# Transposes of the attention probabilities issued ahead of the next block's query products on TensorE

## What was changed

In every unit the four transposes of the probabilities, with their waits, now stand ahead of the query product and its waits, behind the values and the routing. No instruction is added or left out, and no other engine's order is touched.

```diff
@@ tensor, step(k, par), in unit s @@
-                n, p2, i, there = piece(k, par, s)
-                if there:
-                    if i == 0:
-                        pe.wait_ge(s_ll, k + 2)
-                    at_least(pe, s_q, n)
-                    query(pe, psQ, p2, i)
-
                 n, p2, u, there = unit(k, par, s + 1)
                 if there:
                     pe.wait_ge(s_pn, n + 1)
@@
                     for c in range(4):
                         last = pe.transpose(psT[:, c * P:c * P + P], pn[u % 2][:, c, :], t["ident"][:, :])
                     last.then_inc(s_T, 1)
+
+                n, p2, i, there = piece(k, par, s)
+                if there:
+                    if i == 0:
+                        pe.wait_ge(s_ll, k + 2)
+                    at_least(pe, s_q, n)
+                    query(pe, psQ, p2, i)
+
                 if s == 0 and front:
```

## The computation

```python
x = layer_norm(x, ln_m_g, ln_m_b)            # context, 64 rows per sequence
lat = layer_norm(latents, ln_l_g, ln_l_b)    # the tokens, 64 rows
q = lat @ Wq
kv_input = jnp.concatenate([x, lat], axis=1) # 128 keys per sequence
kv = kv_input @ Wkv
k, v = jnp.split(kv, 2, axis=-1)
q, k, v = (split_heads(q), split_heads(k), split_heads(v))   # 16 heads of 64
dots = jnp.einsum('bhid,bhjd->bhij', q, k) * scale
attn = jax.nn.softmax(dots, axis=-1)
out = jnp.einsum('bhij,bhjd->bhid', attn, v)
return out.transpose(0, 2, 1, 3).reshape(b, m, heads * dim_head) @ Wout
```

## Baseline

| | |
|---|---|
| median of 3 runs | 972.96 us |
| the profiled execution's own time, and its span | 974.67 us, 972.2 us |
| TensorE (PE) busy | 887.5 us, 91% |
| VectorE (DVE) busy | 711.6 us, 73% |
| ScalarE (ACT) busy | 629.7 us, 65% |
| GpSimd (POOL) busy | 459.3 us, 47% |
| chain that ended last | PE 45%, issue 18%, POOL 14%, ACT 11%, DVE 10% |

### Profiler output for the unedited kernel

One profiled execution on the slowest core, in us unless ns is written; L12 is line 12 of the kernel. 1 busy time (PEld: TensorE's weight loads), 2 busy tenths in 40 slices (PEclk: granted clock), 3 DMA queues, 4 the chain that ended last, 5 costly groups with the idle time before them and its releaser, 6 DMA issues.

```text
span 972.2 us, 19677 instructions
## 1 busy us (share of the span) xinstructions
PE 887.5 (91%) x5992; PEld 748.7 (77%) x5992; DVE 711.6 (73%) x1734; ACT 629.7 (65%) x1825; POOL 459.3 (47%) x535
## 2 busy tenths in 40 slices
PE   6898998999999999999989999999799959999980
PEld 4566665788888888888877888887699959987870
DVE  3878898776677767777778888879786636875664
ACT  6877888677777777777766767776355525542225
POOL 1001103553435434443435664535277757777774
PEclk9989999999999999999999999999999979999995
DMA  9732300000000000000000150001667748862214
GB/s 286 264 149 97 119 1 12 12 9 4 13 12 12 6 5 11 11 11 2 12 12 12 31 169 25 24 28 34 183 169 215 212 133 219 218 171 51 55 49 114
DMA packets 86918, 77.07 MB, mean 79 GB/s; under 512 B 8768, under 2 KB 76736, under 8 KB 85952
## 3 DMA queue, kind: packets, MB, share of 16 engines
q1 hardware_dynamic: 78656, 59.43, 20.5%
q0 software_dynamic: 8192, 16.79, 6.4%
HBM read 38.44 MB, written 35.65 MB: 76 GB/s over the span
## 4 chain that ended last, share of the span: by engine, by line
PE 45%; issue 18%; POOL 14%; ACT 11%; DVE 10%; DMA 1%; DVEq 0%; ACTq 0%; POOLq 0%; SPq 0%
PE PA L1077 8%; PE PZ L1085 7%; POOL xs_rows L624 6%; PE PB L934 6%; PE PU L1049 6%; POOL got L630 4%; PE PB L1111 4%; ACT probs L1298 3%; PE PA L1200 2%; PE PZ L1200 2%; PE PU L1214 2%; DVE nmx L1698 2%; PE PB L1189 1%; PE PZ L1168 1%; POOL pnorm L1460 1%
## 5 line engine op out<-in xcount | busy, mean ns | idle before, releaser
L1298 ACT ACTIVATE probs<-PA,nmx 128x128 f32<-128x128 f32 x512 | 181.1, 367 | 134.1 <-DVE nmx L1698 133.9
L1460 POOL TENSOR_TENSOR pnorm<-probs,rec 128x512 f32<-128x512 f32 x90 | 94.5, 1050 | 186.1 <-DVE rec L1737 185.9
L630 POOL DMA_INDIRECT got<-y_rows,rows x128 | 128.2, 1002 | 45.7 <-issue 37.8
L624 POOL DMA_INDIRECT xs_rows<-xall,rows x128 | 127.4, 995 | 43.7 <-issue 36.7
L934 PE MATMUL PB<-lat_hi,m_parts 128*128 128x256 f32 x492 | 138.7, 344 | 4.0 <-DVE lat_lo L1686 3.8
L1077 PE MATMUL PA<-kvT,qT 128*128 128x128 f32 x1024 | 134.8, 275 | 0.0
L1085 PE MATMUL PZ<-pT,kvtok 128*128 128x512 f32 x256 | 131.9, 597 | 1.4 <-DVE pT L1717 1.2
L1717 DVE COPY pT<-PB 128x512 f32<-128x512 f32 x128 | 88.1, 688 | 55.4 <-PE PB L1111 54.9
L1077 PEld LDWEIGHTS PA<-kvT,qT 128*128 128x128 f32 x1024 | 125.2, 191 | 0.7 <-issue 0.7
L1049 PE MATMUL PU<-oT_hi,n_parts 128*128 128x256 f32 x512 | 122.6, 303 | 1.2 <-DVE oT_lo L1704 1.0
L934 PEld LDWEIGHTS PB<-lat_hi,m_parts 128*128 128x128 f32 x492 | 84.3, 189 | 32.1 <-issue 21.5
(11 more groups left out here) (256 smaller groups left out, 2029.7 us busy)
## 6 DMA issues: line engine op xcount, KB each, us to landing
xs_rows<-zero_rows SPq DMA_DIRECT2D x24, 512.0 KB, 5.4
xj<-xs_rows SPq DMA_DIRECT2D x48, 256.0 KB, 3.9
y_rows<-yj SPq DMA_DIRECT2D x48, 256.0 KB, 2.5
xin<-in_x_dram SPq DMA_DIRECT2D x8, 256.0 KB, 3.6
raw<-in_ctx_dram SPq DMA_DIRECT2D x32, 64.0 KB, 2.3
raw<-xall SPq DMA_DIRECT2D x32, 64.0 KB, 2.1
xs_rows<-xall,rows POOLq DMA_INDIRECT x128
w<-in_L_ffn_gate_w_dram SPq DMA_DIRECT2D x2, 1024.0 KB, 6.7
```

What stands on the lines that cost most here:

```text
L624: pl.indirect_dma_start(xs_rows[g][:, :], bass.IndirectOffsetOnAxis(ap=rows[:, k, i:i + 1], axis=0), xall[:, i, :], None).then_inc(s_sc[g] ...
L630: pl.indirect_dma_start(got[:, i % GT * TOPK + k, :], None, y_rows[:, :], bass.IndirectOffsetOnAxis(ap=rows[:, k, i:i + 1], axis=0)).then_ ...
L1298: act.activation(pr[u % 2][:, c, :], psS[u % 2][:, c * P:c * P + P], ACT.Exp, bias=nmx[u % 2][:, c:c + 1], accum_out=sm[u % 2][:, c:c + 1] ...
L1460: pl.tensor_tensor(pn[u % 2][:, :, :], pr[u % 2][:, :, :], rec[u % 2][:, :].rearrange("p (c o) -> p c o", o=1).broadcast_to([P, 4, P]), AL ...
```

## Expected

The prediction took TensorE to bound the kernel: 972.96 us, less 3 for waits hidden, plus 7 for waits exposed, summed to 977 us. It predicted 976.5 us, with a range of 968 to 985 us.

## Timing with the edit

Change in run time: -0.9%.

| | before | after |
|---|---|---|
| median of 4 runs | 973.55 us (970.83 to 974.86) | 963.49 us (963.35 to 965.17) |
| the profiled execution's own time, and its span | 974.67 us, 972.2 us | 963.36 us, 960.9 us |
| VectorE's wait for the transposes in the attention | 54.9 us, 84 times | 9.8 us, 27 times |

The ratio is 0.991, with a 95% interval of 0.9887 to 0.9933: faster by about 10 us, where slower by 3 was forecast.

What follows compares the result with a forecast made beforehand.

Steps and rivals of the forecast that it cites:

- TensorE is the bound, so only waits move: Where the change acts, TensorE is busy 98.92 of 100 us; no work is removed, so only its waits can move.
- The transposes fill the wait for the latents: Unit whose query product waits for the latents: transposes run meanwhile, 6 us at most, half counted, 3 us won.
- The transposes lose the query product as their cover: Three or four of a block's eight units fall short by some 0.3 us, half paid: 7 us over about 14 blocks.
- The strongest way to the other side: VectorE's copy and later work come sooner, 4 to 5 us stay hidden: 968.5 us; chance 0.22 (over 0.3% faster).

## Looking back

### Why the prediction was wrong

The main cause of the outcome is that VectorE waited for the transposes of the probabilities. Its copy of them stands in its program in front of the routing, the reciprocal of the next unit's probabilities and the next row maximum, and the trace shows these only after it. It lost 54.9 us in 84 such waits before and 9.8 us in 27 after. With the transposes 0.72 us earlier all of that work came 0.72 us earlier wherever it had been held, and so did the probabilities. Holding the copy back alone, with TensorE's new order kept, took the kernel from 963.49 to 979.08 us. In the profiled executions the change gives 10.63 us from block 1 on (5.36 in blocks 1 to 9, 5.27 behind them) and costs 2.96 us in block 0.

- *TensorE is the bound, so only waits move.* Right: in the stretch from 300 to 400 us it was busy for 98.92 us and then for all 100, and no work was added or left out.
- *The transposes fill the wait for the latents, of which half is given back: 3 us.* Right for this effect by itself: with the transposes first in that one unit only, the kernel took 969.71 us against 973.07, 1.90 us less in blocks 1 to 9 and 1.03 us less after them. In a block near 365 us that unit won 0.44 us and the next gave 0.18 back. In the whole change it is not a term of its own: with that unit left in the old order and all others in the new one, 9.50 of the 10.63 us stayed, since the latents came sooner by themselves.
- *The transposes lose the query product as their cover and would wait in three or four units of each block, 7 us in all, since the probabilities don't come sooner.* This is the step that failed. The sum set the end of the probabilities' multiplication (`pnorm`) in the old trace, 401.15, against the new start of the transposes, 400.83, as if the old end stood fast. But it hung on the transposes of the unit before through VectorE's queue. At the same place of the new trace `pnorm` ends 0.46 us after the start of the value product, not 1.18 us, and the transposes follow without waiting. In blocks 1 to 9 they start within 0.10 us of the end of `pnorm` in 7 of 72 units. With the copy held they do so in 40 of 72, those blocks take 4.57 us more than before, and the time is 979.08 us, near the forecast 976.5: the forecast priced a kernel in which VectorE isn't released. That the two lie so near is partly luck, for block 0 adds 3.26 us there that the sum didn't have, block 10 adds 2.73, and the blocks behind it take 2.95 us less than before.
- *The strongest way to the other side: the copy comes sooner, VectorE's later work with it, 968.5 us.* This is what happened; it was named and given too little weight, and its price was 5 us short. It counted the wait for the latents alone. It left out that TensorE also waits for VectorE where the routing is counted: three waits of 1.37, 0.67 and 1.47 us before were 0.66, none and 0.76 us after, and the three units around them took 15.75 us before, 13.63 after, and 15.82 with the copy held. From block 11 on VectorE does the normalisation too, and there the change took 5.16 us off; with the copy held 2.95 us of that stayed, so in that experiment only 2.21 us of it hang on the release. The transposes' filling of the wait for the latents is a part of the rest, as 1.03 us came off behind block 9 with that alone; how the remainder divides isn't shown. One cost in this stretch shows on a single instruction of block 11, VectorE's marking of the chosen experts (`hot`): 1.52 us before, from 558.56 to 560.08, while GpSimd's multiplication `kvn` ran from 558.53 to 559.80, and 0.42 us after the change, when it ran ahead of `kvn`; each of the two reads two tiles in SBUF. The Trainium skill, "SBUF — State Buffer", section "SBUF: two separate sides", says that a VectorE operation with two inputs in SBUF and a GpSimd operation that reads SBUF exclude each other for a whole instruction, whichever starts first; the times of this one pair agree. The row maximum behind it came at 560.01, with its scores issued at 557.13. Block 11 took 33.23 and 33.03 us in the two kernels in which the pair met (before, and with the transposes first in one unit only), and 31.36 to 31.75 us in the four in which it didn't. The kernel with the copy held is one of these four, so to escape this meeting isn't the release's work alone.
- *Nothing was said of block 0.* There the exposed wait is real: VectorE and GpSimd still work for the mixer, one transpose group waited 2.08 us, TensorE's clock then fell to 0.70 on average over 5 us, and the block took 34.26 us for 31.30. With the old order kept in block 0 alone it took 31.40 us; the total, 963.27 us against 963.49, doesn't resolve that gain.

What stays open: 3.6 us of the 11.3 us between the two profiled spans lie outside the attention. No run attributes them; the other traces differ there by as much (the first value product starts between 186.49 and 190.25 us), so I take them for scatter, which is argued and not shown. The granted clock ahead of the attention speaks for it: in unchanged code it was 0.86 and 0.80 in the two stretches from 40 to 60 us before and 1.00 there after, but 1.00 before and 0.83 after from 160 to 170 us. Open too is how the late gain that stays with the copy held comes about.

### What to carry to other kernels

Before setting an old arrival time against a new need, follow the arriving work back: if it queues behind something that waits for the instruction you move, it moves too, and the cover isn't lost. In a software pipeline over in-order engines look for the wait of an engine that isn't the bound (here 54.9 us of VectorE, before a copy) and for what stands behind it; moving its source forward can shorten the whole loop, also where the bounding engine shows hardly any wait (here 2.2 us over 7 times between 220 and 485 us, while blocks 2 to 8 each got 0.36 to 0.58 us shorter). Look as well for the few places where the bounding engine waits for that other one: here three such units gave 2.1 us. Treat the first and last blocks apart, since there other work fills the queues and the same move can cost.

### What the runs showed of the hardware

A short wait on TensorE costs more than its idle time in the profile. Before, the waits for the latents came to 3.8 us over 11 times. The unit with such a wait near 376 us ran 4.25 us, against 3.62 us once the wait was gone, 0.63 us for a wait shown as 0.37. The starts account for the rest. The wait is counted from the end of the value product, 1.02 us after its start, whereas the next matmul otherwise starts 0.86 us after it: 0.16 us. And behind the wait the second matmul of the query product starts 0.22 us after the first, whereas they are otherwise 0.12 us apart: 0.10 us.

After the wait of 2.08 us in block 0 the granted clock was 0.70 on average over 5 us, that is partly the lower level of 1.2 GHz; before, TensorE stood for 0.80 us at that place and kept 1.00. The same wait of 2.1 us with a fall of the clock behind it stands in all three kernels with the new order in block 0, and in none of the three with the old one.
